# A causal attention block with a ternary gate on one core: the output projection in three float32r products, and a new order of all engines

## The chip, the core and the metric

The kernel runs on one core of a Trainium2 chip. The metric is device time in microseconds of one execution; lower is better. Engines are named as in the profile: PE (TensorE, matrix products and transposes), PEld (its weight loads), DVE (VectorE), ACT (ScalarE), POOL (GpSimd) and SP (SyncE, which here only issues DMAs).

## The reference

For 1024 tokens of width 512, 32 heads of 16 that share 8 heads of keys and values, all in float32:

```python
xn = layernorm(x)
q, k, v = rope(xn @ Wq), rope(xn @ Wk), xn @ Wv
scores = q @ k.T / 4, causal mask
s = softmax(scores) @ v @ Wo
g = silu(xn @ ternary(weight).T)       # per 128 inputs of a row: sign * mean |w|, 0 where small
out = x + s * g
```

## The kernel before, in words

All of it is written in raw instructions with semaphores. Five strings, one for each engine (`ORDER`), say in which order an engine takes its steps; a letter is a step, and `LETTERS` says which. Each engine walks its string and waits inside a step for what the step needs. The strings were found by a search outside the kernel. `UNIT` gives to each product that needs a large piece of PSUM one of three units of two banks (`UNITS`), `MISC_BANK` is one bank for transposes, gate and output products, `ACC_BANK` collects the values.

The work goes in 16 blocks: 8 groups of heads in the first half of the tokens (b = 0), then the same 8 in the second half. The steps, by their letters on PE:

- `x`, `p`, `q`, `k`: a tile of 128 tokens is turned (L803), projected to q, k and v (`project`, L824: 512 and 256 columns for each of four chunks of the input, f32), rotated on DVE and summed on POOL, and q and k are turned again. K goes through PE as a float32r product with the identity (L845). q and k are each split into a high float32r part and the rest, and lie stacked in 48 rows, so that one float32r product gives a nearly exact score.
- `M`: scores for the row maxima (`score_for_max`, L856), always two heads at a time in two halves of the rows. DVE reduces them (`maximum`, L706 off the diagonal, L711 on it).
- `r`: the maxima, split in two by POOL (`split`), are turned, copied by ACT and sent through DRAM into two more rows of the stacked q.
- `S`: scores less the maximum (L874), ACT's exponential (L608), on the diagonal a mask by POOL (`mask`, L537).
- `V`: values (L890, f32, four heads in four column groups of 32), four times two instructions for a step.
- `b`: the sums are turned back (`turn_back`, L898) and divided by DVE (L726, L729) into `attn`.
- `w`, `l`: the ternary weight is turned (L810), and `linear` (L907) gives the gate, ACT's tanh and DVE's product put it over the normalised input in `xnT`.
- `m`, `o`: `merge` (L922) turns a tile of `attn`, ACT copies it into `attnT` (L629), and `project_out` (L934) multiplies one chunk of 128 of it by `w_out`, in f32. `PARTS` lists 12 parts: four tiles of four chunks, four of three, and for these the last chunk as a part of its own (the tail, from `TAIL` on, in banks of their own). DVE's `finish` (L741) takes the gate in, and `add` adds x: on POOL (L544) for the first eight parts, on DVE (L748) for the tail.
- `z`: `keep` (L795), products of zeros whose result nobody reads; `KEEP` says how many each of them makes.

An f32 product is two instructions on PE, a float32r product one. The lines of the weights:

```python
w_qkv = sb("w_qkv", [P, DC, QKV])      # Wq, Wk, Wv; Wo takes the first 512 of each row later
w_out = w_qkv[:, :, 0:D]
```

## Time and profile before

| what | value |
|---|---|
| median of 3 runs | 346.37 us (346.3 to 348.51) |
| the profiled execution | 350.19 us |
| its span, first to last instruction | 348.5 us |
| mean granted clock of PE over the span | 0.98 |
| busy: PE, DVE, ACT, POOL | 334.7, 261.5, 200.9, 81.6 us |

The profile is of one execution, so its durations are compared with its own time. A matmul's duration in the trace goes from its start to its last result, and the next starts before that; the cost of one in a run is read from start to start, or from pieces of the chain of waits, which have no overlap. The granted clock is 1.00 at 2.4 GHz and 0.50 at 1.2 GHz.

### The profile page before, as it was taken

How to read it: one execution, taken by the hardware profiler on the slowest of the kernel's cores; microseconds unless marked ns; L12 is line 12 of the kernel's file. 1: busy time of each engine (PE TensorE's matmuls, PEld its weight loads, DVE VectorE, ACT ScalarE, POOL GpSimd, SP SyncE). 2: the span in 40 equal slices, each digit the busy share in tenths (PEclk: the TensorE clock that was granted, in tenths of full speed). 3: DMA queues.
4: the chain of work that ended last, by engine and by line, in shares of the span. 5: the costliest groups of instructions: out<-in, count | busy, mean ns of one | idle time of the engine just before them, and what ended most of it. 6: DMA issues, size and time to landing. Idle time of an engine off the chain costs nothing.

```text
span 348.5 us, 6543 instructions
## 1 busy us (share of the span) xinstructions
PE 334.7 (96%) x2114; PEld 164.9 (47%) x2114; DVE 261.5 (75%) x733; ACT 200.9 (58%) x282; POOL 81.6 (23%) x131
## 2 busy tenths in 40 slices
PE   7999998998999999999999999999999999999983
PEld 7566677564344453444434444434344343443431
DVE  1788797788488879998998899998989987501016
ACT  3456523128456765345666674856757578998710
POOL 3033525223223322103201102105022020420421
PEclk9999999899599999999999999999999999999999
DMA  8710154000216222302200002113201201040003
GB/s 267 252 37 3 18 97 68 3 6 1 49 33 218 39 47 49 52 1 49 39 10 4 3 0 51 23 28 55 87 0 28 53 3 36 0 157 0 2 0 120
DMA packets 11967, 17.32 MB, mean 50 GB/s; under 512 B 2400, under 2 KB 4192, under 8 KB 11936
## 3 DMA queue, kind: packets, MB, share of 16 engines
q1 hardware_dynamic: 10592, 16.26, 19.4%
q10 hardware_dynamic: 1344, 0.66, 0.6%
q8 instruction: 18, 0.29, 0.3%
q14 instruction: 13, 0.11, 0.1%
HBM read 8.26 MB, written 2.36 MB: 30 GB/s over the span
## 4 chain that ended last, share of the span: by engine, by line
PE 83%; issue 8%; ACT 3%; DVE 2%; POOL 2%; POOLq 0%; DVEq 0%; ACTq 0%
PE bank L890 18%; PE bank L856 15%; PE bank L874 13%; PE bank L824 13%; PE bank L907 10%; PE bank L934 5%; PE bank L795 3%; PE bank L845 2%; PE bank L898 2%; ACT probs L608 1%; DVE bank L711 1%; POOL x_ring L544 1%; PE bank L803 1%; PE bank L865 1%; PE bank L833 1%
## 5 line engine op out<-in xcount | busy, mean ns | idle before, releaser
L608 ACT ACTIVATE probs<-bank 128x1024 f32<-128x1024 f32 (+2 forms) x160 | 145.6, 938 | 66.3 <-PE bank L874 65.5
L711 DVE CUSTOM_DVE_ANT_0 bank<-bank,causal 128x128 f32<-128x128 f32 (+3 forms) x256 | 118.4, 522 | 24.6 <-PE bank L856 24.1
L706 DVE TENSOR_REDUCE m_neg<-bank 128x2 f32<-128x1024 f32 x64 | 77.1, 1223 | 8.4 <-PE bank L856 7.8
L890 PE MATMUL bank<-probs,v_all 128*32 128x512 f32 (+3 forms) x768 | 78.0, 499 | 0.0
L537 POOL TENSOR_SCALAR_AFFINE_SELECT probs<-probs 128x512 f32<-128x512 f32 x64 | 40.5, 636 | 158.4 <-ACT probs L608 158.4
L856 PE MATMUL bank<-kst,qst 48*128 48x512 f32 (+3 forms) x384 | 67.3, 393 | 2.8 <-ACT probs L608 1.3
L874 PE MATMUL bank<-qst,kst 50*128 50x512 f32 (+3 forms) x384 | 67.8, 393 | 1.6 <-DVE m_neg L711 0.8
L874 PEld LDWEIGHTS bank<-qst,kst 50*128 50x128 f32 x384 | 35.5, 189 | 44.8 <-issue 42.5
L856 PEld LDWEIGHTS bank<-kst,qst 48*128 48x128 f32 x384 | 34.8, 187 | 43.5 <-issue 40.7
L824 PE MATMUL bank<-w_qkv,xnT 128*128 128x256 f32 (+1 forms) x128 | 47.2, 506 | 0.9 <-ACT xnT L568 0.9
L711 DVE DVE_READ_ACCUMULATOR2_ANT m_neg<- 128x1 f32 x256 | 36.3, 142 | 0.0
L907 PE MATMUL bank<-w_linT,xnT 128*128 128x512 f32 x64 | 35.0, 657 | 0.0
L934 PE MATMUL bank<-w_qkv,attnT 128*128 128x512 f32 x64 | 32.6, 621 | 0.9 <-DVE attn L729 0.9
L824 PEld LDWEIGHTS bank<-w_qkv,xnT 128*128 128x128 f32 x128 | 23.4, 196 | 14.0 <-issue 11.0
L890 PEld LDWEIGHTS bank<-probs,v_all 128*32 128x32 f32 x768 | 17.5, 108 | 26.1 <-issue 22.4
L741 DVE SCALAR_TENSOR_TENSOR gated<-bank,xnT 128x512 f32<-128x512 f32 x12 | 8.2, 688 | 26.4 <-PE bank L934 25.9
L508 POOL TENSOR_TENSOR roped<-rope_a,rope_b 128x640 f32<-128x640 f32 x8 | 13.0, 1620 | 38.9 <-DVE rope_b L682 38.9
L934 PEld LDWEIGHTS bank<-w_qkv,attnT 128*128 128x128 f32 x64 | 10.4, 189 | 11.8 <-issue 10.6
L907 PEld LDWEIGHTS bank<-w_linT,xnT 128*128 128x128 f32 x64 | 10.8, 196 | 10.4 <-issue 9.7
L599 ACT ACTIVATE kst<-bank 128x1024 fp32r<-128x1024 f32 x8 | 8.2, 1022 | 9.0 <-PE bank L845 9.0
L795 PE MATMUL bank<-drained 64*128 64x128 f32 (+1 forms) x66 | 10.9, 338 | 1.1 <-DVE drained L751 1.1
L618 ACT ACTIVATE drained<-bank 128x512 f32<-128x512 f32 x16 | 9.5, 593 | 4.1 <-PE bank L890 4.1
(67 smaller groups left out, 222.1 us busy)
## 6 DMA issues: line engine op xcount, KB each, us to landing
x_ring<-L_attn_x SPq DMA_DIRECT2D x16, 256.0 KB, 2.9
qst<-q_high SPq DMA_DIRECT2D x64, 64.0 KB, 2.3
qst<-q_low SPq DMA_DIRECT2D x32, 64.0 KB, 2.3
out<-x_ring SPq DMA_DIRECT2D x8, 256.0 KB, 2.1
w_qkv<-L_attn_Wq SPq DMA_DIRECT2D x4, 256.0 KB, 5.5
probs<-L_ffn_weight SPq DMA_DIRECT2D x1, 1024.0 KB, 8.9
w_qkv<-L_attn_Wo SPq DMA_DIRECT2D x1, 1024.0 KB, 5.3
qst<-m_home SPq DMA_DIRECT2D x32, 8.0 KB
```

The costliest lines, as they stand in the source:

```text
L508: pool.tensor_tensor(roped[:, t % 2, :], rope_a[:, :], rope_b[:, :], ALU.add).then_inc(roped_done, 1)
L537: pool.affine_select(out=p, in_=p, compare_op=ALU.is_ge, fill=0.0, base=0, pattern=[[0, HG], [1, P]], channel_multiplier=-1).then_inc(mask ...
L608: act.activation(to, pair_view(b, p, w), ACT.Exp, scale=SM_SCALE).then_inc(exp_done, 1)
L706: dve.tensor_reduce(to, pair_view(b, p, w), AX.X, ALU.max, negate=True).then_inc(max_taken, 1)
L711: last = dve.tensor_tensor_reduce(scores, scores, causal[:, W - w:W], -1.0, -LOWEST, ALU.add, ALU.min, accum_out=to[:, i, r:r + 1])
L795: pe.matmul(bank[:, ACC_BANK, 0:P], drained[rows, 0:P], drained[rows, 0:P], start=True, stop=True)
L824: last = pe.matmul(bank[:, dst, 0:hi - lo], xnT[:, c, t * P:(t + 1) * P], w, start=(c == 0), stop=(c == DC - 1))
L856: last = pe.matmul(bank[:, b + r, i * w:(i + 1) * w], qst[rows, buf, q, s % SPAN * P:(s % SPAN + 1) * P], kst[rows, g, h * W:h * W + w], s ...
L874: last = pe.matmul(bank[:, b + r, i * w:(i + 1) * w], kst[rows, g, kt * P:(kt + 1) * P], qst[rows, buf, q, W - w:W], start=True, stop=True)
L890: last = pe.matmul(bank[j * 2 * HD:(j + 1) * 2 * HD, ACC_BANK, W - w:W], v_all[:, g, kt, :], probs[:, r % PROBS, j, W - w:W], start=(kt == ...
L907: last = pe.matmul(bank[:, MISC_BANK, :], xnT[:, c, t * P:(t + 1) * P], w_linT[:, c, :], start=(c == 0), stop=(c == DC - 1))
L934: last = pe.matmul(bank[:, out_bank(k), :], attnT[:, k % 2, (c - lo) * P:(c - lo + 1) * P], w_out[:, c, :], start=(c == lo), stop=(c == hi ...
```

## The change

Three things. The output projection is split: POOL writes, for each of the four chunks of Wo, a rounded high part (`w_out_high`) and the rest (`w_out_low`), both float32r (`wo_split`); ACT's copy of the turned tile becomes its high part `attnT_high`, and a new step of DVE (`merge_low`) takes the rest of it, `attnT_low`, from the bank. `project_out` then makes three float32r products, high by high, high by low and low by high, in place of one in f32, and the first of them waits for all four chunks of Wo to be split. The semaphore `merge_copied`, for which PE waits, now comes from DVE's step. `KEEP` has one entry: the products of zeros at the start stay and the other two groups, of 8 and 10 products (16 and 18 instructions), go. And the five strings and `UNIT` are other ones.

```diff
-KEEP = (15, 8, 10,)
+KEEP = (15,)
...
+    "DVE": {"l": "merge", "m": "moments", "i": "invert", "R": "rotate", "k": "k_rest", "q": "q_rest",
...
+    "POOL": {"W": "wo_split", "r": "rope_sum", "s": "split", "k": "mask", "q": "quantise", "a": "add"},
...
-    "SP": "ffffllllsslslsxwxlslslssllslsslslloxxsslxsosooxxxoooo",
+    "SP": "ffffllllssxxlslslslswlssllxxssllsloslsossoxxoxxoooo",
...
+        w_qkv_home = nc.sbuf_base
         w_qkv = sb("w_qkv", [P, DC, QKV])
+        w_out_low = nc.alloc_sbuf_tensor_at("w_out_low", [P, DC, QKV], F32R, offset=w_qkv_home)
...
-        attnT = nc.alloc_sbuf_tensor_at("attnT", [P, 2, D], F32, offset=early)
-        gated = nc.alloc_sbuf_tensor_at("gated", [P, 2, D], F32, offset=early + 2 * D * 4)
+        attnT_high = nc.alloc_sbuf_tensor_at("attnT_high", [P, 2, D], F32R, offset=early)
+        attnT_low = nc.alloc_sbuf_tensor_at("attnT_low", [P, 2, D], F32R, offset=early + 2 * D * 4)
+        gated = nc.alloc_sbuf_tensor_at("gated", [P, 2, D], F32, offset=early + 4 * D * 4)
+        w_out_high = nc.alloc_sbuf_tensor_at("w_out_high", [P, DC - 1, D], F32R, offset=early + 6 * D * 4)
...
+        def out_high(c):
+            if c < DC - 1:
+                return halves(w_out_high[:, c, :])
+            return w_out_low[:, 0:2, D:QKV]
+
+        def halves(ap):
+            return ap.rearrange("p (i n) -> p i n", i=2)
...
+            def wo_split(c):
+                if c == 0:
+                    pool.wait_ge(wout_in, 16)
+                    pool.wait_ge(q_turned, NT)
+                    pool.wait_ge(k_turned, NT)
+                whole = halves(w_out[:, c, :])
+                pool.tensor_copy(out_high(c), whole).then_inc(wout_high, 1)
+                pool.wait_ge(wout_high, c + 1)
+                pool.tensor_tensor(halves(w_out_low[:, c, 0:D]), whole, out_high(c), ALU.subtract).then_inc(wout_split, 1)
...
-                act.activation(attnT[:, k % 2, 0:n], bank[:, merge_bank(k), 0:n], ACT.Copy).then_inc(merge_copied, 1)
+                act.activation(attnT_high[:, k % 2, 0:n], bank[:, merge_bank(k), 0:n], ACT.Copy).then_inc(merge_high, 1)
...
+            def merge_low(k):
+                dve.wait_ge(merge_high, k + 1)
+                n = (PARTS[k][2] - PARTS[k][1]) * P
+                dve.tensor_tensor(attnT_low[:, k % 2, 0:n], bank[:, merge_bank(k), 0:n], attnT_high[:, k % 2, 0:n],
+                                  ALU.subtract).then_inc(merge_copied, 1)
...
-                        pe.wait_ge(wout_in, 16)
+                        pe.wait_ge(wout_split, DC)
...
-                last = pe.matmul(bank[:, out_bank(k), :], attnT[:, k % 2, (c - lo) * P:(c - lo + 1) * P], w_out[:, c, :],
-                                 start=(c == lo), stop=(c == hi - 1))
+                high, low = (a[:, k % 2, (c - lo) * P:(c - lo + 1) * P] for a in (attnT_high, attnT_low))
+                w_high, w_low = out_high(c), halves(w_out_low[:, c, 0:D])
+                for i, (a, w) in enumerate(((high, w_high), (high, w_low), (low, w_high))):
+                    last = pe.matmul(bank[:, out_bank(k), :], a, w, start=(c == lo and i == 0),
+                                     stop=(c == hi - 1 and i == 2))
```

How the instructions stand now, at three places. First PE from the first products for the maxima to the projections of the sixth and seventh tile (`kst,qst` is a maximum step, `drained` the zeros, `w_qkv,xnT` a projection, `ident_r,k_parts` the turn of K, `ident,probs` that of the ternary weight); before:

```order
L833 MATMUL bank<-ident,roped 128x128 x4
L795 MATMUL bank<-drained 128x128 x8
L845 MATMUL bank<-ident_r,k_parts 128x128 x8
L856 MATMUL bank<-kst,qst 128x384 x2
L795 MATMUL bank<-drained 128x128 x10
L856 MATMUL bank<-kst,qst 128x384 x2
L856 MATMUL bank<-kst,qst 128x512 x2
L810 MATMUL bank<-ident,probs 128x128 x4
L856 MATMUL bank<-kst,qst 128x512 x2
L845 MATMUL bank<-ident_r,k_parts 128x128 x8
L856 MATMUL bank<-kst,qst 128x128 x4
L856 MATMUL bank<-kst,qst 128x256 x4
```

The same place of the changed kernel:

```order
L868 MATMUL bank<-ident,roped 128x128 x4
L891 MATMUL bank<-kst,qst 128x384 x2
L880 MATMUL bank<-ident_r,k_parts 128x128 x8
L891 MATMUL bank<-kst,qst 128x384 x2
L891 MATMUL bank<-kst,qst 128x512 x4
L845 MATMUL bank<-ident,probs 128x128 x4
L880 MATMUL bank<-ident_r,k_parts 128x128 x8
L868 MATMUL bank<-ident,roped 128x128 x4
L891 MATMUL bank<-kst,qst 128x128 x4
L891 MATMUL bank<-kst,qst 128x256 x4
L859 MATMUL bank<-w_qkv,xnT 128x512
```

Both groups of zeros are gone, a maximum stands ahead of the turn of K, and the next turn of q stands ahead of two maxima. Second, the end of DVE's program (`attn` is the last division, `gated` a `finish`, `x_ring` an `add`); before:

```order
L729 TENSOR_TENSOR attn<-bank,rden 128x4x64
L741 SCALAR_TENSOR_TENSOR gated<-bank,xnT 128x512 x3
L748 TENSOR_TENSOR x_ring<-gated,x_ring 128x512 x2
L741 SCALAR_TENSOR_TENSOR gated<-bank,xnT 128x512 x2
L748 TENSOR_TENSOR x_ring<-gated,x_ring 128x512 x2
```

and in the changed kernel:

```order
L758 TENSOR_TENSOR attn<-bank,rden 128x4x64
L769 TENSOR_TENSOR attnT_low<-bank,attnT_high 128x128
L776 SCALAR_TENSOR_TENSOR gated<-bank,xnT 128x512
L769 TENSOR_TENSOR attnT_low<-bank,attnT_high 128x128
L776 SCALAR_TENSOR_TENSOR gated<-bank,xnT 128x512
L769 TENSOR_TENSOR attnT_low<-bank,attnT_high 128x128
L783 TENSOR_TENSOR x_ring<-gated,x_ring 128x512
L776 SCALAR_TENSOR_TENSOR gated<-bank,xnT 128x512
L769 TENSOR_TENSOR attnT_low<-bank,attnT_high 128x128
L783 TENSOR_TENSOR x_ring<-gated,x_ring 128x512
L776 SCALAR_TENSOR_TENSOR gated<-bank,xnT 128x512 x2
L783 TENSOR_TENSOR x_ring<-gated,x_ring 128x512 x2
```

Four subtractions of 128 columns now stand between the finishes, one of them behind the first add. Third, POOL in the middle, where Wo is split (`AFFINE_SELECT` is a mask, `m_parts` the split of the maxima), which before had masks and splits of maxima alone; in the changed kernel:

```order
L566 AFFINE_SELECT probs<-probs 128x4x128 x4
L558 CAST w_out_high<-w_qkv 128x512
L560 TENSOR_TENSOR w_out_low<-w_qkv,w_out_high 128x512
L558 CAST w_out_high<-w_qkv 128x512
L560 TENSOR_TENSOR w_out_low<-w_qkv,w_out_high 128x512
L547 CAST m_parts<-m_join 128x2x8
L549 TENSOR_TENSOR m_parts<-m_join,m_parts 128x2x8
L566 AFFINE_SELECT probs<-probs 128x4x128 x4
```

Two of the four pairs stand here together ahead of a split of the maxima; the first pair stands some eleven masks earlier, the last four masks later.

## Rows read from the trace of the kernel before

**Rows 1.** The page: busy time by engine, granted clock by slices, chain by engine.

```profile
PE 334.7 (96%) x2114; PEld 164.9 (47%) x2114; DVE 261.5 (75%) x733; ACT 200.9 (58%) x282; POOL 81.6 (23%) x131
...
PEclk9999999899599999999999999999999999999999
...
PE 83%; issue 8%; ACT 3%; DVE 2%; POOL 2%; POOLq 0%; DVEq 0%; ACTq 0%
```

**Rows 2.** Busy time by stage, with the granted clock (PEclk).

```profile
core 0: us, PE busy (x) PEld busy (x) DVE busy (x) ACT busy (x) POOL busy (x), PEclk, DMA share, GB/s
...
52.00:61.70 9.70, 8.66 (x66) 6.94 (x65) 7.72 (x31) 3.70 (x7) 5.16 (x6) 1.00 0.39 64
61.70:65.10 3.40, 3.40 (x6) 1.69 (x5) 2.60 (x11) 0.32 (x1) 1.33 (x2) 0.50 0.00 0
...
82.20:85.60 3.40, 2.46 (x22) 1.25 (x20) 2.83 (x17) 3.16 (x5) 1.00 (x3) 1.00 0.00 0
85.60:95.90 10.30, 10.30 (x39) 4.01 (x37) 4.89 (x17) 4.61 (x7) 2.54 (x4) 0.50 0.25 41
96.00:303.00 207.00, 204.89 (x1437) 90.05 (x1436) 181.84 (x499) 132.25 (x167) 42.25 (x81) 1.00 0.18 38
303.00:331.00 28.00, 27.84 (x185) 11.16 (x183) 2.75 (x6) 24.21 (x31) 6.34 (x9) 1.00 0.15 49
```

**Rows 3.** Chain of waits in order of time: start us, us, what.

```profile
16.38 2.58 PE bank L824 x8
...
34.95 0.84 PE bank L845 x8
...
50.33 1.98 PE bank L795 x16
...
53.72 2.01 PE bank L795 x18
...
61.38 4.48 PE bank L824 x8
...
90.27 2.00 PE bank L907 x2
...
106.30 1.05 PE bank L907 x2
...
143.85 2.77 PE bank L907 x6
...
210.19 1.91 PE bank L934 x4
```

**Rows 4.** PE in order of time at 217 us: start us, us, what.

```profile
217.70 0.50 PE L856 MATMUL bank<-kst,qst 48*128 48x512 f32 x2
218.00 0.42 PE L874 MATMUL bank<-qst,kst 50*128 50x512 f32 x2
```

**Rows 5.** Groups of instructions: count, busy us, mean ns, idle before.

```profile
L824 PEld LDWEIGHTS bank<-w_qkv,xnT 128*128 128x128 f32 x128 | 23.4, 196 | 14.0 <-issue 11.0 <-ACT xnT L568 1.6
...
L694 DVE TENSOR_TENSOR q_low<-bank,q_high 128x512 fp32r<-128x512 f32 x8 | 5.5, 689 | 1.3 <-ACT q_high L592 1.3
...
L537 POOL TENSOR_SCALAR_AFFINE_SELECT probs<-probs 128x512 f32<-128x512 f32 x64 | 40.5, 636 | 158.4 <-ACT probs L608 158.4
...
L512 POOL TENSOR_TENSOR probs<-probs 128x512 f32<-128x512 f32 x4 | 5.2, 1301 | 3.7 <-DVE probs L665 3.7
```

**Rows 6.** DVE in order of time at 53 us; in brackets the idle time before.

```profile
53.76 0.57 DVE L711 CUSTOM_DVE_ANT_0 bank<-bank,causal 128x384 f32<-128x384 f32 x1 [1.25 <-PE bank L856]
...
56.17 0.57 DVE L711 CUSTOM_DVE_ANT_0 bank<-bank,causal 128x384 f32<-128x384 f32 x1 [0.72 <-PE bank L856]
```

**Rows 7.** DVE in order of time at the end.

```profile
341.57 0.69 DVE L741 SCALAR_TENSOR_TENSOR gated<-bank,xnT 128x512 f32<-128x512 f32 x1 [0.48 <-POOL x_ring L544]
...
344.58 1.28 DVE L748 TENSOR_TENSOR x_ring<-gated,x_ring 128x512 f32<-128x512 f32 x2
```

More of the change, by code:

```diff
@@ L113 @@
            "q": "q_out", "r": "rows", "D": "drain", "w": "w_out", "m": "merge", "E": "score", "g": "gate"},
-    "DVE": {"m": "moments", "i": "invert", "R": "rotate", "k": "k_rest", "q": "q_rest", "c": "scales",
-           "s": "signs", "M": "max", "j": "join", "b": "back", "g": "gate", "f": "finish", "a": "add"},
-    "POOL": {"r": "rope_sum", "s": "split", "k": "mask", "q": "quantise", "a": "add"},
+    "DVE": {"l": "merge", "m": "moments", "i": "invert", "R": "rotate", "k": "k_rest", "q": "q_rest",
+           "c": "scales", "s": "signs", "M": "max", "j": "join", "b": "back", "g": "gate", "f": "finish",
+           "a": "add"},
+    "POOL": {"W": "wo_split", "r": "rope_sum", "s": "split", "k": "mask", "q": "quantise", "a": "add"},
     "SP": {"f": "fetch", "l": "load", "s": "store", "w": "w_fetch", "x": "x_again", "o": "write"},
@@ new lines @@
+    "ACT": "dnxdddnnxdnxndxddsxnxnnqvvxxskqvqvksqskkvsqkvswkqrwwvrqswkvEEEqEEErEEEEDEgEErEEEEEDsgrEEEDEEErDEkEEE"
+           "ErEEEgEEErEDgEEEDEgEEEErEEEDgEEEEEDgEErEEEEEEEEEEEEDEgEEmEErEEEEEEEErEDmEEEEEEEEEEEErEEEDEmEEEEEEEEE"
+           "rEDmEEEEEEEEEEEEEDEEEEErEEEEEEEEEEDEEErEmEEEEEEEEEEmDEEEEEEmEEEEEEmDmmmm",
+    "DVE": "mimmiimmiRimmiimciRqskRsqkRqskqksRMMkRMqMkMMMqMMMMMRMMqkMRMMMMqMMMMMMMMgMMbMMMMgMMkMMbMMMMbMbMMMMMMM"
+           "gMMMMMMMgMbMMMMMgjMbMMMMMMMMMgMbMMMMMMjgMMMMbMMMMMMMMMjMgMMlMMMbMMMMMMjfMMMMMlMMMbMMMMMMjMMfMMMMMMMl"
+           "MMbMMMjMMfMMMMMlMMbMMMMMMMjMMMMMfMMMMMbMMbjlflbflflblflflaflaffaa",
@@ new lines @@
+    "POOL": "rrrqrqqqrrssrrkskkkkkkskskkkkskkkkkskkkskWkkkkkkkskkkkWWskkkksWkkkskkkkksaakskkkkakkkskkkkskakkkakkk"
+            "kaaa",
+    "SP": "ffffllllssxxlslslslslswlssllxxssllsloslsossoxxoxxoooo",
+}
+UNIT = ("1201220101022021021201221210110120120210212101201120101201201201021201021202101021021021201201021020"
+        "1201202120102121002120102102012012010120120120120120102120102012021021202102012102101202011202110210"
+        "2102012010210121201202102102101201201201021201201202102102012012012010210120212012010201210201210210"
+        "201201210120120121021010102102102121")
@@ L186, in sequences @@
         "DVE": {
+            "merge": of_parts,
             "moments": of_tiles,
@@ L201, in sequences @@
         "POOL": {
+            "wo_split": of_chunks,
             "rope_sum": of_tiles,
@@ L545, in add @@
                                    ALU.add).then_inc(summed, 1)
-            walk("POOL", {"rope_sum": rope_sum, "quantise": quantise, "split": split, "mask": mask, "add": add})
+            walk("POOL", {"wo_split": wo_split, "rope_sum": rope_sum, "quantise": quantise, "split": split, "mask": mask, "add": add})
         @block.scalar
```

32 lines of the change are left out of this document (11 added, 21 removed).

## Prediction

> **What bounds the kernel now.** I read the page first, then a table by stage, then the chain of waits in order of time, then single stretches of TensorE (PE) and VectorE (DVE). The page has PE busy for 96% of the span, and the chain that ended last lies on PE for 83% of it, with DVE at 2% and ScalarE (ACT) at 3% [rows 1]. PE's busy share is no measure of peak, so the table by stage counts for more. From 96 to 303 us, where maxima, scores, values, gate products and the first output products are interleaved, PE is busy 204.9 of 207 us and DVE 181.8, that is 88% [rows 2]. So PE is first and DVE is second with little room: work taken from PE there turns into time, up to what DVE leaves. Ahead of it, from 52 to 96 us, PE has less to do: of 9.7 us between 52 and 61.7 it is busy 8.66, and part of that is zeros; between 82.2 and 85.6 it is busy 2.46 of 3.4 us. Right behind each of these two thin stretches the granted clock stands at 0.50, the lower level of 1.2 GHz, for 3.4 us and for 10.3 us [rows 2]. Elsewhere the rows have 1.00, which is 2.4 GHz.
>
> The durations come from one profiled execution of 350.19 us, span 348.5 us and 1.7 us around it. The median of the runs is 346.37 us, 3.8 us or 1.1% less. I make the sum against the profiled execution and take the same number of microseconds from the median.
>
> **The output products.** An output product of one chunk is 512 columns in f32, and PE runs it as two instructions. In the chain two instructions of this kind take 1.05 us and six take 2.77 us, so four more cost 1.72, 0.43 us each; the four of L934 at 210 us take 1.91 [rows 3]. One chunk is 0.86 us of PE. There are 16 + 12 + 4 = 32 chunks (64 instructions).
>
> In its place come three float32r instructions of 512 columns over 128 rows. No row of before shows exactly that. The bounds: the projections interleave instructions of 512 and 256 columns, each with its own weight load, and eight of them take 2.58 us, which is 4 x 0.43 + 4 x 0.215 [rows 3]; an instruction that streams as many column passes as one float32r product of 512 columns (half of 0.43) costs 0.215 us. The float32r pairs of 48 and 50 rows, 512 columns, start 0.30 us apart with a new operand loaded in between [rows 4]. A float32r pass that took two steps a column would be 0.43, and the pairs exclude that for their shape. The one float32r product over all 128 rows, the turn of K, takes 0.84 us for eight of 128 columns, 0.105 each [rows 3], which could be the load or the stream. I take 0.215, the row with full weight loads, and keep 0.30 and 0.43 as ends. A chunk is then 0.645 us, 0.215 less.
>
> What is hidden by whom: each of the three products has its own load, and 0.215 holds only if loads stay beneath streaming. The rows show that they can: 128 loads of the projections have a mean of 196 ns [rows 5] and yet a 256-column instruction costs no more than 0.215. The Trainium skill, in "TensorE: Matmul & The Clock Gate", section "The mechanism", says that a weight load overlaps matmuls under way only when its row group differs. By that rule the 96 loads, in place of 64, would each stand bare between full-height products; the projections' rows disagree, and no run here shows it for float32r.
>
> Of 32 chunks the last four (the tail parts) end on another chain, below. So 28 x 0.215 = 6.0 us off PE. Twelve of the 28 come behind the last maximum, where ACT is busy 24.2 of 28 us [rows 2]; the 2.6 us that they give fit into the 3.8 us that ACT leaves, so I count them whole.
>
> **What the split adds.** ACT's copy keeps its size. DVE gets 12 subtractions that read a bank and an SBUF tile, as the remainder of q does at 689 ns for 512 columns [rows 5]. By the order four of them, of 512 columns, lie before DVE's last maximum: 4 x 0.69 = 2.8 us in a stage where DVE has 25 us left. Behind DVE's subtraction stand the maxima that free PE's banks. Bounds 0 and 2.8; DVE is idle 12% of that stage, so most of it finds room, and I take 0.5 us. The four of 384 columns come when DVE has almost nothing to do.
>
> GpSimd (POOL) gets four copies and four subtractions of 512 columns. Its 512-column operations on two tiles take 1.30 us [rows 5], so a pair is some 2.6 us and all of it 10.4. Queued behind a pair are masks (0.64 us each) and once the split of a row maximum; PE's value products wait for the mask. POOL is busy 42 of 207 us there [rows 2], and that idle time hides the pairs: I take 0. If a mask were late each time the price is 4 x 2.6 = 10.4 us at most; a gain is not to be had from it. The first output product now waits for all four, and in the new order the fourth stands well ahead of POOL's first add.
>
> **The zeros.** The two inner groups go: 16 and 18 instructions, 1.98 and 2.01 us of the chain [rows 3], 4.0 us. They run while PE has little else, so their end isn't the gain. Behind each, the next maximum reaches DVE late: DVE waits 1.25 us at 53.8 and 0.72 us at 56.2 for PE's product L856 [rows 6], and both products stood behind zeros. Next late is DVE itself. So 2.0 us; ends 0 and 4.0, and below nothing by way of the clock.
>
> **The clock.** In the stretches at 0.50, eight instructions of the projection take 4.48 us against 2.58, and two of the gate product 2.00 against 1.05, twice [rows 3]: 3.8 us, with the scores and values between them about 5 us (an estimate). The new order still has its first scores, exponentials and maxima at this place with no long product among them; before the first gate product PE now has eight score steps and four value steps, against seven and two. So a fall can come again. The first thin stretch loses its zeros; in exchange six maximum steps stand between the turn of q and the next four projections there, seven before. I take half back, 2.5 us. Ends: all 5 gained, or as much as the rival below lost.
>
> **The tail.** From the last add of POOL on, DVE sets the end: it waits 0.48 us for POOL's add at 341.57 and then runs without a gap, adds at 344.58 last [rows 7], then the write. The new order puts the subtraction of the last part into this run: a 128-column one, about 0.3 us (an estimate: 0.69 us for 512 columns, a quarter of the columns and a fixed part). With one transpose more ahead of the last full part, 0.4 us. The last four chunks therefore bring nothing; the three of the part before do.
>
> The sum: -6.0 + 0.5 + 0 - 2.0 - 2.5 + 0.4 = **-9.6 us**: 350.2 becomes 340.6 in a profiled execution, and the median 346.4 becomes **336.8**. PE's other steps keep their number: 160 maxima, 160 scores, 96 values, so the switches between kinds of products cost the same.
>
> **The rivals.**
> First, DVE takes over the middle stage. For it: 88% busy, and 2.8 us more work. Against it: it waits for PE there, not PE for it (2% of the chain). If the 16 chunks before the last maximum buy nothing and the 2.8 us count in full, with the clock's falls as before: 2.8 - 2.6 (12 chunks) - 2.0 + 0.4 = -1.4, that is 345.0.
>
> Second, slower: the granted clock stays at 0.50 for longer. Its place is 52 to 96 us, where the zeros went and the thin stretches lie. Price by the rows: 5 us lost in 13.7 us at the lower level, 0.37 us for each. Without the clock's term the sum is -7.1; slower by 1% needs +3.5, so 10.6 us lost beyond before's, some 29 us more at 0.50. It turns the sum from 19 us more. With 30 us more, which is all that is left of the 44: 346.4 - 7.1 + 11.1 = 350.4. For it: the clock fell twice here although PE was busy for most of each thin stretch. Against it: most of these 44 us hold long projections at 1.00 in the table.
>
> Third, slower too: the full-height float32r products take 0.43. 28 x (1.29 - 0.86) = +12.0, in place of -6.0: 354.8. The break-even of the whole sum is at 0.33 us a product. Against it are the pairs at 0.30 [rows 4].
>
> Fourth, the weight load of each product stays bare in front of it, as the turn of K with 0.105 for 128 columns may show [rows 3]: a product costs 0.215 + 0.105 = 0.32, three 0.96 against 0.86: 28 x 0.10 = +2.8 in place of -6.0, and 346.4 - 0.8 = 345.6. Against it are the projections at 0.215 [rows 3, 5]. It is what the rule of the Trainium skill quoted above ("TensorE: Matmul & The Clock Gate", "The mechanism") would do here.
>
> That the change doesn't do what it says would be the clock falling just as long: 339.3, inside the forecast.
>
> **How the numbers follow.** This kernel's measurement tells about 1% from no change: 342.9 and 349.8 are the bounds. Forecast 0.73, with its own range 331 to 342; DVE 0.12; clock 0.07; pace 0.03; loads 0.05. The forecast lies below 342.9 but for a small part (0.71), and a third of DVE's case too (0.04): faster 0.76 with a little of the loads' case. Within 1%: the rest of DVE and loads and the forecast's edge, 0.15. Slower: clock and pace, less the clock's mild cases, 0.09. The range: below, all ends together are -6.0 - 4.0 - 5.0 + 0.4, 331.8, and a better order could add 1; above, it takes in DVE's case and that of bare loads: 331 to 345.5.
>
> **What would show it.** Right: the line of the output products has 96 instructions that start 0.215 us apart within a run; DVE waits less for the products of the maxima near 50 to 60 us; the same steps between the first gate product and the last maximum take less, and DVE's share there rises to about 90%; the stretches at 0.50 sum to some 7 us. Wrong: starts 0.3 us apart or more (pace or loads); DVE without idle time and PE waiting for it; stretches at 0.50 longer than 14 us; value products that wait for masks behind POOL's pairs.

## The result, and the profile after

The changed kernel takes 360.63 us, the median of 4 runs from 357.27 to 361.79; the kernel before, beside it, 347.44 us over 4 runs. The ratio is 1.036, with an interval from 1.027 to 1.045. The forecast was 336.8 us with a range from 331 to 345.5: wrong in sign, and outside the range. The profiled execution took 359.72 us with a span of 357.9, so 9.4 us more span than before. An execution that took over 1.5% more than the fastest of the same kernel enters no median and no ratio in this text.

First the page of the changed kernel, the lines that answer to [rows 1]: busy time, granted clock by slices, chain by engine.

```profile
PE 334.4 (93%) x2110; PEld 169.9 (47%) x2110; DVE 269.6 (75%) x745; ACT 201.6 (56%) x282; POOL 90.0 (25%) x139
...
PEclk9999997896699978999999999999999999999998
...
PE 85%; DVE 7%; issue 3%; ACT 3%; DVEq 0%; ACTq 0%
```

PE has the same busy time as before, 334.4 us against 334.7, over a span that is 9.4 us longer: what was added is time in which PE waits, and part of its busy time is at the lower clock. DVE's share of the chain went from 2 to 7%. The clock line dips in three places, before in two.

The table by stage of the changed kernel, in answer to [rows 2]. Its steps stand later than before, so the windows follow the clock's stretches and the stages, not the same microseconds.

```profile
core 0: us, PE busy (x) PEld busy (x) DVE busy (x) ACT busy (x) POOL busy (x), PEclk, DMA share, GB/s
52.00:58.50 6.50, 5.22 (x33) 3.62 (x32) 6.38 (x22) 3.11 (x6) 1.54 (x1) 1.00 0.62 103
58.50:65.30 6.80, 6.80 (x23) 4.44 (x23) 5.14 (x24) 1.51 (x2) 0.42 (x2) 0.50 0.12 20
82.40:96.10 13.70, 12.66 (x69) 6.41 (x69) 7.18 (x32) 8.23 (x11) 3.04 (x7) 0.50 0.19 31
96.00:126.00 30.00, 28.39 (x217) 12.73 (x215) 25.56 (x106) 17.32 (x26) 8.57 (x18) 1.00 0.21 36
126.00:130.30 4.30, 2.47 (x21) 1.85 (x20) 2.71 (x10) 1.89 (x3) 0.00 (x0) 0.98 0.35 61
130.30:137.20 6.90, 6.90 (x39) 3.69 (x37) 3.16 (x15) 4.13 (x6) 2.33 (x5) 0.52 0.01 3
...
160.00:310.00 150.00, 146.83 (x1005) 65.14 (x1005) 134.12 (x321) 95.18 (x114) 30.55 (x53) 1.00 0.13 25
310.00:340.00 30.00, 29.58 (x223) 14.29 (x223) 5.76 (x14) 25.92 (x33) 7.07 (x11) 1.00 0.16 54
```

Three things are to be seen. The stretches at the lower level, 1.2 GHz, sum to 6.8 + 13.7 + 6.9 = 27.4 us, against 3.4 + 10.3 = 13.7 before [rows 2]; the prediction had them fall to some 7. Each sum is of one execution, but the mean clocks of all runs point the same way: 0.954 to 0.967 for the changed kernel, 0.971 to 0.991 for the kernel before. One is new, at 130 us, in a stage that ran at 1.00 in the profile of before; ahead of it PE is busy 2.47 of 4.3 us. And between 160 and 310 us, where the clock is whole, PE is idle 3.2 of 150 us, where before it was idle 2.1 of 207.

The chain of waits of the changed kernel, the pieces that answer to [rows 3]: start us, us, what.

```profile
61.37 4.75 PE bank L859 x8
...
95.21 1.48 PE bank L942 x2
...
220.38 0.89 PE bank L972 x3
...
225.50 2.27 PE bank L972 x9
```

L859 is the projection, L942 the gate product, L972 the output product. Eight projections in the first stretch at 0.50 take 4.75 us, against 2.58 at the full clock [rows 3], and two gate products 1.48 at the end of the second, against 1.05. The output chunk can be read from the last two lines: nine products less three are two chunks, (2.27 - 0.89) / 2 = 0.69 us a chunk, against 0.86 before [rows 3]. That is 0.23 us a product; the prediction took 0.215.

PE of the changed kernel in order of time within one such run of products, in answer to [rows 4]; and the groups by line, in answer to [rows 5].

```profile
225.77 0.39 PE L972 MATMUL bank<-w_out_low,attnT_high 128*128 128x512 f32 x1
226.00 0.39 PE L972 MATMUL bank<-w_out_high,attnT_low 128*128 128x512 f32 x1
226.23 0.40 PE L972 MATMUL bank<-w_out_high,attnT_high 128*128 128x512 f32 x1
```

```profile
L925 PE MATMUL bank<-probs,v_all 128*32 128x512 f32 (+3 forms) x768 | 79.5, 512 | 0.0
...
L972 PEld LDWEIGHTS bank<-w_out_high,attnT_low 128*128 128x128 f32 x24 | 4.5, 188 | 1.1
L560 POOL TENSOR_TENSOR w_out_low<-w_qkv,w_out_high 128x512 fp32r<-128x512 f32 x3 | 3.8, 1283 | 0.2
...
L558 POOL CAST w_out_high<-w_qkv 128x512 fp32r<-128x512 f32 x3 | 1.8, 612 | 3.9 <-DMA w_qkv<-L_attn_Wo 3.9
```

The products start 0.23 us apart although each has a weight load of 188 ns: the loads stay beneath the streaming. The value products (L925) have no idle time before them, so no mask behind POOL's pairs is late. A pair on POOL is 0.61 + 1.28 = 1.9 us, below the 2.6 estimated.

To see where the 9.4 us came from I use marks that both kernels pass: the first and the last start of one line. Before, the row maxima and the gate products:

```profile
L711 DVE CUSTOM_DVE_ANT_0 bank<-bank,causal x256: 286/512/734, 48.4 to 301.0; 128x128 f32<-128x128 f32 x32, 128x256 f32<-128x256 f32 x32, 128x384 f32<-128x384 f32 x32, 128x512 f32<-128x512 f32 x32
L907 PE MATMUL bank<-w_linT,xnT x64: 592/592/1222, 90.2 to 198.2; 128*128 128x512 f32 x64
```

And in the changed kernel:

```profile
L740 DVE CUSTOM_DVE_ANT_0 bank<-bank,causal x256: 289/514/734, 50.2 to 313.1; 128x128 f32<-128x128 f32 x32, 128x256 f32<-128x256 f32 x32, 128x384 f32<-128x384 f32 x32, 128x512 f32<-128x512 f32 x32
L942 PE MATMUL bank<-w_linT,xnT x64: 592/592/1117, 95.1 to 209.3; 128*128 128x512 f32 x64
```

Each row gives shortest, median and longest duration in ns and then the first and last start in us. Cut at these marks, the spans are, in us:

```
                 to first max  to first gate  to last gate  to last max  to the end   span  clock
before               48.4          41.8          108.0         102.8        47.5      348.5  0.980
changed              50.2          44.9          114.2         103.8        44.8      357.9  0.958
difference           +1.8          +3.1           +6.2          +1.0        -2.7       +9.4
```

The marks don't bound quite the same steps. In the new order two maxima and two scores more stand ahead of the last gate product, some 1.2 us at about 0.3 us a step (an estimate from [rows 4]), and three value steps stand ahead of the last maximum that stood behind it before, 1.4 us (shown further down). So of the +6.2 some 5 are a loss, and of the -2.7 some 1.3 are a gain. Only the last part got shorter; there, 12 of the 28 chunks are projected. The loss lies in the parts before, above all between the first and the last gate product.

DVE at the end, in answer to [rows 7]: start us, us, then in brackets the idle time before it.

```profile
350.10 0.28 DVE L769 TENSOR_TENSOR attnT_low<-bank,attnT_high 128x128 fp32r<-128x128 f32 x1
350.85 0.69 DVE L783 TENSOR_TENSOR x_ring<-gated,x_ring 128x512 f32<-128x512 f32 x1 [0.47 <-POOL x_ring L573]
...
354.06 1.28 DVE L783 TENSOR_TENSOR x_ring<-gated,x_ring 128x512 f32<-128x512 f32 x2
```

The wait for POOL's add is the same 0.47 us, and a subtraction of 128 columns costs 0.28, as estimated. The tail isn't where the time went.

### The profile page after: what moved, and what is told of

The parts are those of the page before. It is cut to its first block, busy times and chain, and to the rows that moved or that the text cites. A ratio compares the mean times of both kernels' runs of the same rounds, so it can differ in the third digit from the quotient of the medians.

```text
span 357.9 us, 6556 instructions
## 1 busy us (share of the span) xinstructions
PE 334.4 (93%) x2110; PEld 169.9 (47%) x2110; DVE 269.6 (75%) x745; ACT 201.6 (56%) x282; POOL 90.0 (25%) x139
## 4 chain that ended last, share of the span: by engine, by line
PE 85%; DVE 7%; issue 3%; ACT 3%; DVEq 0%; ACTq 0%
PE bank L925 20%; PE bank L891 15%; PE bank L909 13%; PE bank L859 12%; PE bank L942 9%; PE bank L972 6%; DVE bank L740 3%; ACT probs L637 2%; PE bank L933 2%; PE bank L830 2%; PE bank L880 2%; PE bank L957 1%; PE bank L838 1%; PE bank L868 1%; DVE m_neg L740 1%
## 5 line engine op out<-in xcount | busy, mean ns | idle before, releaser
L925 PE MATMUL bank<-probs,v_all 128*32 128x512 f32 (+3 forms) x768 | 79.5, 512 | 0.0
L891 PE MATMUL bank<-kst,qst 48*128 48x512 f32 (+3 forms) x384 | 69.5, 406 | 6.8 <-DVE m_neg L740 3.0
L891 PEld LDWEIGHTS bank<-kst,qst 48*128 48x128 f32 x384 | 35.6, 195 | 50.7 <-issue 48.7
L859 PE MATMUL bank<-w_qkv,xnT 128*128 128x256 f32 (+1 forms) x128 | 47.4, 509 | 0.7 <-ACT xnT L597 0.7
L942 PE MATMUL bank<-w_linT,xnT 128*128 128x512 f32 x64 | 34.0, 636 | 0.1
L859 PEld LDWEIGHTS bank<-w_qkv,xnT 128*128 128x128 f32 x128 | 23.6, 198 | 15.9 <-issue 13.7
L925 PEld LDWEIGHTS bank<-probs,v_all 128*32 128x32 f32 x768 | 18.2, 111 | 26.8 <-issue 22.7
L769 DVE TENSOR_TENSOR attnT_low<-bank,attnT_high 128x512 fp32r<-128x512 f32 (+2 forms) x12 | 6.1, 508 | 13.0 <-ACT attnT_high L658 13.0
L972 PE MATMUL bank<-w_out_low,attnT_high 128*128 128x512 f32 x40 | 14.9, 405 | 1.0 <-DVE attnT_low L769 1.0
L942 PEld LDWEIGHTS bank<-w_linT,xnT 128*128 128x128 f32 x64 | 10.5, 192 | 10.4 <-issue 10.0
L647 ACT ACTIVATE drained<-bank 128x512 f32<-128x512 f32 x16 | 9.6, 597 | 8.7 <-PE bank L933 5.3
L880 PE MATMUL bank<-ident_r,k_parts 128*128 128x128 f32 x64 | 9.2, 289 | 2.7 <-DVE k_parts L718 2.6
L933 PE MATMUL bank<-ident,drained 128*128 128x128 f32 x64 | 10.8, 294 | 0.8 <-ACT drained L647 0.7
```

What stands on the lines that cost most here:

```text
L859: last = pe.matmul(bank[:, dst, 0:hi - lo], xnT[:, c, t * P:(t + 1) * P], w, start=(c == 0), stop=(c == DC - 1))
L880: last = pe.matmul(banks_flat[:, at:at + P], both, ident_r[:, :], start=True, stop=True)
L891: last = pe.matmul(bank[:, b + r, i * w:(i + 1) * w], qst[rows, buf, q, s % SPAN * P:(s % SPAN + 1) * P], kst[rows, g, h * W:h * W + w], s ...
L925: last = pe.matmul(bank[j * 2 * HD:(j + 1) * 2 * HD, ACC_BANK, W - w:W], v_all[:, g, kt, :], probs[:, r % PROBS, j, W - w:W], start=(kt == ...
L933: last = pe.transpose(bank[:, MISC_BANK, i * P:(i + 1) * P], drained[:, i * P:(i + 1) * P], ident[:, :])
L942: last = pe.matmul(bank[:, MISC_BANK, :], xnT[:, c, t * P:(t + 1) * P], w_linT[:, c, :], start=(c == 0), stop=(c == DC - 1))
```

## The experiments

Each kernel ran beside the kernel before on the same chip. Times are medians, with the ratio to before and its interval; the clock is that of the profiled execution.

### Which part of the change costs: products or order

The change has three parts that can be taken apart: the order of the steps, the split, the zeros. Four kernels take them one at a time. The first is the kernel before without the two inner groups of zeros.

```diff
-KEEP = (15, 8, 10,)
+KEEP = (15,)
```

> The order and the f32 output products of before, only the two inner groups of zeros left out. If the zeros are the cause of the loss (theory Z): the first stretch at 0.50 begins some 3 us earlier and lasts about twice its 3.4 us, and the time is 5 to 10 us above before. If the new order is the cause (theory O) or the split (theory S): within 2 us of before, 344 to 349 us.

Measured: 349.07 us, 0.9988 (0.9921 to 1.0055), clock 0.968. DVE there, in answer to [rows 6], and the table by stage:

```profile
51.78 0.57 DVE L717 CUSTOM_DVE_ANT_0 bank<-bank,causal 128x384 f32<-128x384 f32 x1 [0.17 <-PE bank L862]
...
53.79 0.57 DVE L717 CUSTOM_DVE_ANT_0 bank<-bank,causal 128x384 f32<-128x384 f32 x1 [0.33 <-PE bank L862]
```

```profile
52.50:62.70 10.20, 9.05 (x34) 6.14 (x35) 9.53 (x37) 3.04 (x6) 5.68 (x7) 0.50 0.25 41
...
83.20:93.40 10.20, 10.20 (x45) 3.73 (x41) 4.66 (x18) 4.43 (x7) 2.49 (x6) 0.50 0.25 40
```

The step was seen rightly as far as it went: DVE's waits of 1.25 and 0.72 us [rows 6] are down to 0.17 and 0.33, 1.5 us. But the lower clock now stands from 52.5 to 62.7 us in place of 61.7 to 65.1, 20.4 us in all against 13.7 in the two profiled executions, and takes it back.

Second, the old order and the old zeros, with the split: DVE's and POOL's steps of the changed kernel put into the old rows.

```diff
-            last = pe.matmul(bank[:, out_bank(k), :], attnT[:, k % 2, (c - lo) * P:(c - lo + 1) * P], w_out[:, c, :],
+            for i, (a, w) in enumerate(((high, w_high), (high, w_low), (low, w_high))):
+                last = pe.matmul(bank[:, out_bank(k), :], a, w, start=(c == lo and i == 0),
```

> The order and the zeros of before, with the output projection split: the subtractions of DVE put into its old string where ACT's copies ended in the trace of before, the four pairs of POOL behind the same masks as in the changed kernel. Theory O (the new order loses, the split gains): 3 to 6 us below before, 341 to 344 us. Theory S (DVE's subtractions and the longer wait eat more than PE gains): 350 us or more. Theory Z: as O.

Measured: 348.6 us, 0.9995 (0.9933 to 1.0058), clock 0.981. That lies between what the two theories expected. The split alone brings nothing that can be measured, though its products are faster.

Third, the new order with f32 products and without the split, zeros left out as in the changed kernel.

```diff
-            for i, (a, w) in enumerate(((high, w_high), (high, w_low), (low, w_high))):
+            last = pe.matmul(bank[:, out_bank(k), :], attnT[:, k % 2, (c - lo) * P:(c - lo + 1) * P], w_out[:, c, :],
```

> The new order with the output projection of before: no steps of POOL or DVE for the split, f32 products, no inner zeros. Theory O: as slow as the changed kernel or slower by what the split gains, 358 to 366 us, with 27 us or so at 0.50. Theory S: near before, 345 to 350 us. Theory Z: 352 to 358 us.

Measured: 364.7 us, 1.0422 (1.0346 to 1.0498), clock 0.953. So the order alone is 4.2% slower, no less than the whole change. Whether the split gives some of it back isn't clear: the intervals of 1.0422 and 1.036 overlap.

Fourth, the changed kernel with the two groups of zeros put back ahead of the same two turns of K.

```diff
-KEEP = (15,)
+KEEP = (15, 8, 10,)
```

> The changed kernel with the two groups of zeros put back ahead of the same two turns of K as before. Theory Z: back to 350 us or less, with the first stretch at 0.50 gone or halved. Theory O: less than 4 us better than the changed kernel, 354 to 362 us, since the stalls near 40 us and 128 us stay. Theory S: no change beyond 3 us.

Measured: 361.68 us, 1.036 (1.0277 to 1.0443), clock 0.963, the ratio of the changed kernel itself. The missing zeros aren't the cause.

### Where in the order the loss lies

Four kernels run one order up to a point and the other behind it. Each engine takes the steps that it had begun at the point, about 100 or 200 us (103 and 213 in the new order), in the first order, and what is left in the second. The two orders have not always done the same steps by then, so up to eight steps of a row near the seam stand as in neither. All have f32 products, and the zeros of the order that they begin with. The diffs show PE's row at the seam.

```diff
-"SVVSMMllSMMVVrMSbSVVSMSlSMMlMSlMlMMVrSVS"
+"SVVSMMllSMVVMSMVVrSbSSMlMSSlMMllVMMrSSVM"
```

> f32 output products throughout. Every engine takes the steps that it had begun by 100 us in the trace of before, in the old order and with the old zeros, and all that is left in the new order. Theory E (the new order loses in the first stage alone: three quantise pairs of POOL ahead of two sums of the rotation, and the two thin stretches at 0.50): within 3 us of before. Theory M (the loss is spread over the stages: by 100 us 4 to 6 us, by 205 us 10, by the end 15): 8 to 11 us above before.

Old to 100 us, then new: 360.82 us, 1.0399 (1.0332 to 1.0466), clock 0.973.

```diff
-"lMSlMMSlSMVVMSMVVrSbSSMlMSSlMMllVMMrSSVM"
+"lMSlMMSlSMMVVrMSbSVVSMSlSMMlMSlMlMMVrSVS"
```

> The other way: the steps begun by 103 us in the trace of the new order without split come in the new order, the rest in the old one; f32 products, no inner zeros. Theory E: 12 to 16 us above before. Theory M: 4 to 6 us above before.

New to 103 us, then old: 352.91 us, 1.016 (1.0108 to 1.0212), clock 0.962.

```diff
-"SlSMlSMVMSSVMSMmSMVMSMVrSbSMMooMSMoSMoMS"
+"SlSMlSMVMSMMSSmMVSSMVrMSMbSVMMSoMSVMMSVM"
```

> As the first of these, cut at 200 us of the trace of before. Theory M: 5 to 6 us above before, lost behind 200 us where no stretch stands at 0.50. If the loss hangs on the clock alone (theory C): within 2 us of before, since the new order's falls of the clock all lie before 140 us.

Old to 200 us, then new: 352.73 us, 1.015 (1.0084 to 1.0217), clock 0.984.

```diff
-"lMMSllMMSVSmMVSSMVrMSMbSVMMSoMSVMMSVMSoo"
+"lMMSllMMSVVSmSMVMSMVrSbSMMooMSMoSMoMSVSM"
```

> As the second, cut at 213 us of the trace of the new order without split. Theory M: 9 to 10 us above before. Theory C: all of it, 14 to 16 us.

New to 213 us, then old: 360.56 us, 1.0346 (1.0274 to 1.0417), clock 0.953.

The loss is spread over the whole kernel. Cut at 100 us, the new order costs 1.6% ahead of the cut and 4.0% behind it; cut at 200 us, 3.5% and 1.5%. Both sums are more than the 4.2% of the whole order, so the parts don't add exactly (what a seam costs by itself was not tried), but the intervals of all four lie above 1. The last part has no fall of the clock: in the kernel with the new order from 200 us on, the marks are 195.8 for the last gate product and 304.3 for the last maximum, 108.5 us at a clock of 1.00, where before takes 102.8:

```profile
L717 DVE CUSTOM_DVE_ANT_0 bank<-bank,causal x256: 283/511/734, 47.6 to 304.3; 128x128 f32<-128x128 f32 x32, 128x256 f32<-128x256 f32 x32, 128x384 f32<-128x384 f32 x32, 128x512 f32<-128x512 f32 x32
L913 PE MATMUL bank<-w_linT,xnT x64: 592/592/697, 88.8 to 195.8; 128*128 128x512 f32 x64
```

What PE waited for there (engine, line, waited for, us, times, longest), first the kernel before from 200 to 303 us:

```profile
PE bank L856 <- ACT probs L608: 0.4, 2, 0.2
```

then the kernel with the new order from 200 us on, from 200 to 309 us:

```profile
PE bank L862 <- ACT probs L614: 1.4, 3, 1.0
PE bank L880 <- DVE m_neg L717: 1.0, 3, 0.4
PE bank L862 <- DVE m_neg L712: 0.5, 2, 0.3
```

L862 is the maximum's product and L880 the score's. PE waits 2.9 us for exponentials and maxima to free the banks that it writes next, 0.4 of it behind the last maximum, against 0.4. That names 2.1 of the 5.7 us. Another part is no loss but moved work: three value steps (24 instructions) that stood behind the last maximum now stand ahead of it. PE around the last maximum, before:

```profile
299.86 0.50 PE L856 MATMUL bank<-kst,qst 48*128 48x512 f32 x2
300.29 1.50 PE L890 MATMUL bank<-probs,v_all 128*32 128x384 f32 x24
```

and with the new order from 200 us on:

```profile
301.70 1.50 PE L896 MATMUL bank<-probs,v_all 128*32 128x384 f32 x24
303.13 0.51 PE L862 MATMUL bank<-kst,qst 48*128 48x512 f32 x2
```

From start to start they take 303.13 - 301.70 = 1.43 us. So the part loses 4.3 us, of which 2.1 are listed waits; the other 2.2 are in no wait that the view lists, and their place was not found.

### Single places of the new order

The new fall at 130 us has a visible stall ahead of it. PE and ACT of the changed kernel in order of time:

```profile
127.69 0.62 PE L933 MATMUL bank<-ident,drained 128*128 128x128 f32 x4
130.06 0.74 PE L909 MATMUL bank<-qst,kst 50*128 50x512 f32 x2 [1.75 <-ACT probs L637]
```

```profile
128.41 0.60 ACT L647 ACTIVATE drained<-bank 128x512 f32<-128x512 f32 x1 [4.06 <-PE bank L933]
128.90 1.02 ACT L637 ACTIVATE probs<-bank 128x1024 f32<-128x1024 f32 x1
```

Each row has start us, us, engine, line and, in brackets, the idle time ahead of it. ACT is idle 4.06 us, because the next thing in its row is a drain (L647) that waits for PE's turn back (L933); the exponential that would free PE's bank stands behind the drain. The experiment swaps the two in ACT's row.

```diff
-"EDEEErDEkEEEEr"
+"EDEEErEDkEEEEr"
```

> The changed kernel with one swap in ACT's string: the first exponential of the fifth block, whose scores are there at 126.5 us, comes ahead of the copy of the fourth block's value sums, which waits for PE until 128.4 us. If an order that lets PE stand still starts a fall of the clock (theory C): the stretch at 0.50 from 130 us on goes, and 3 to 5 us with it. If the stall is only moved: within 1 us of the changed kernel.

Measured: 360.41 us, 1.0328 (1.0259 to 1.0397), clock 0.957: no better than the changed kernel. PE then waits for the next step of ACT, and in the profiled execution the fall comes at the same place and lasts longer:

```profile
129.72 0.59 PE L915 MATMUL bank<-qst,kst 50*128 50x384 f32 x2 [1.08 <-ACT kst L634]
```

```profile
129.90:140.10 10.20, 10.20 (x39) 4.58 (x38) 4.55 (x24) 3.75 (x6) 2.90 (x6) 0.50 0.17 27
```

Nor is a fall in this stage peculiar to the new order. The kernel with the old order up to 200 us has one there:

```profile
124.90:128.30 3.40, 3.40 (x19) 1.46 (x19) 1.30 (x11) 1.55 (x3) 1.27 (x2) 0.50 0.02 5
```

So has the old order with f32 products and DVE's subtractions (below), for 3.4 us from 124.1 on, at 0.51. What sets off the fall at 130 us was not shown; the stall ahead of it is one candidate.

Second, PE's longest wait near 40 us, which I had put down to POOL's steps standing ahead of a rope sum. The first 14 steps of POOL go back to the old order.

```diff
-"rrrqrqqqrrssrrk"
+"rrrqrqrrqsqsrrk"
```

> The changed kernel with the first 14 steps of POOL in the old order, so that three quantise steps no longer stand ahead of the fifth sum of the rotation. PE's idle 2.3 us at 40 us, where it waits for the rest of K, goes. Theory E: 2 to 3 us less than the changed kernel. If that time is hidden by DVE later: within 1 us.

Measured: 361.79 us, 1.0331 (1.0269 to 1.0394), clock 0.958. A miss: the wait that I meant to remove is still there in full.

```profile
42.48 1.97 PE L886 MATMUL bank<-ident_r,k_parts 128*128 128x128 f32 x8 [2.31 <-DVE k_parts L724]
```

It is 2.31 us at 42.44 in the changed kernel too. The trace of DVE shows why POOL doesn't matter: K's remainder (1.26 us, from 41.16) stands behind two steps of the ternary weight, 1.26 and 1.75 us, that begin at 38.31. That it is these two was not tried.

Third, SP alone in the old order, all else in the new, f32 products.

```diff
-"ffffllllssxxlslslslslswlssllxxssllsloslsossoxxoxxoooo"
+"ffffllllsslslsxwxlslslssllslsslslloxxsslxsosooxxxoooo"
```

> The new order with f32 products, SP alone in its old order (loads of q, stores of the maxima, loads of x). If a load ahead of a store holds up the maxima on their way through DRAM: 2 to 5 us below the new order without split, 359 to 362 us. Theory U (PE waits longer for the banks of scores and maxima because the four computing engines' orders fit each other less well than the old ones): within 2 us of it, 362 to 366 us.

Measured: 363.78 us, 1.0445 (1.039 to 1.05). The order of the DMAs isn't the cause. (The row of the changed kernel stands here in full; the diff ahead of the prediction lacks two letters of it.) The rows of PE, ACT and DVE can't be exchanged alone, because the engines would then wait for each other in a circle; that was not tried.

### What the split is worth without the order

The products of the split kernel in the old order are as fast as in the new, and yet nothing came of it. Two kernels take the two halves of the split apart. The first keeps f32 products and adds DVE's 12 subtractions alone, whose result nothing reads, with PE's product waiting for them as in the split.

```diff
-    act.activation(attnT[:, k % 2, 0:n], bank[:, merge_bank(k), 0:n], ACT.Copy).then_inc(merge_copied, 1)
+    act.activation(attnT[:, k % 2, 0:n], bank[:, merge_bank(k), 0:n], ACT.Copy).then_inc(merge_high, 1)
...
+    dve.tensor_tensor(attnT_low[:, k % 2, 0:n], bank[:, merge_bank(k), 0:n], attnT[:, k % 2, 0:n],
+                      ALU.subtract).then_inc(merge_copied, 1)
```

> Order, zeros and f32 output products of before; added are DVE's 12 subtractions alone, of the bank and ACT's copy into a tile that nobody reads, at the same places in DVE's string as in the old order with the split, and PE waits for them before an output product. Theory D (DVE's 2.8 us before the last maximum and the longer wait hand back what the split saves): 3 to 5 us above before. Theory P (the products themselves gain little: a pace of 0.23 to 0.33 us in place of 0.215): within 1 us of before.

Measured: 350.65 us against 348.54, 1.0068 (1.0027 to 1.011): +2.4 us.

The second has the split's three products but no subtraction: its third product takes the high part again in place of the low one, so its result is not the output asked for.

```diff
-    high, low = (a[:, k % 2, (c - lo) * P:(c - lo + 1) * P] for a in (attnT_high, attnT_low))
+    high, low = (a[:, k % 2, (c - lo) * P:(c - lo + 1) * P] for a in (attnT_high, attnT_high))
```

> The old order with three float32r products for each output chunk, but DVE's subtraction left out: the third product takes the high part again, and PE waits for ACT's copy alone. Work of PE and POOL is that of the split. Theory D: 4 to 6 us below before. Theory P: within 2 us of the old order with the whole split.

Measured: 345.91 us, 0.9889 (0.9828 to 0.9949), a gain of 3.9 us (1.8 to 6.0). So the products do buy about what they should, and the subtraction takes nearly all of it: 0.9995 with it, 0.9889 without, 3.7 us by the ratios (0.7 to 6.7 by the two intervals). The waits of PE in the split kernel with the old order:

```profile
PE bank L939 <- DVE attnT_low L775: 1.3, 1, 1.3
PE bank L978 <- DVE attnT_low L775: 1.3, 3, 0.5
```

and in the same kernel without the subtraction:

```profile
PE bank L938 <- ACT attnT_high L663: 0.7, 1, 0.7
```

The output products (L978) wait for DVE, and a turn back (L939) waits longer: 2.6 us against 0.7, half of the 3.7. All of these waits lie behind the last maximum, which stands at 298.1 us in the split kernel. What was one step between two products of PE, ACT's copy, is now two.

I then thought that the price was DVE's time ahead of the last maximum. The next kernel splits only the four parts that come behind the last maximum, where DVE is nearly idle, three chunks each; POOL splits Wo late; the full tiles and the tail stay f32.

```diff
+SPLIT = range(SPAN, TAIL)
...
-                act.activation(attnT_high[:, k % 2, 0:n], bank[:, merge_bank(k), 0:n], ACT.Copy).then_inc(merge_high, 1)
+                to, done = (attnT_high, merge_high) if k in SPLIT else (attnT, merge_copied)
+                act.activation(to[:, k % 2, 0:n], bank[:, merge_bank(k), 0:n], ACT.Copy).then_inc(done, 1)
```

> Order and zeros of before. Only the four parts of three chunks, whose turns come after the last maximum, take the three float32r products; the four full tiles and the tail stay in f32. POOL splits three chunks of Wo in one go at about 285 us, when the full tiles are done. DVE's four subtractions of 384 columns then fall where DVE is idle, none before the last maximum and none in the tail. Theory D (DVE's subtraction is what took the gain): 2 to 3 us below before, 12 chunks at 0.2 us. Theory P (the products gain little wherever they stand): within 1 us of before.

Measured over 12 runs: 349.99 us against 348.48, 1.0016 (0.9984 to 1.0047). That idea falls in its narrow form. Its waits:

```profile
PE bank L942 <- DVE attnT_low L778: 1.3, 1, 1.3
...
PE bank L989 <- DVE attnT_low L778: 0.9, 2, 0.5
```

Before, PE waits there for ACT's copy:

```profile
PE bank L898 <- ACT attnT L629: 0.7, 1, 0.7
```

Even with DVE idle, the longer way from PE's transpose over ACT and DVE back to PE makes it 2.2 us, 1.5 more, of the 2.0 that twelve chunks at 0.17 us give. The last kernel adds four idle products of 128 columns before and four behind the last turn back, since the split kernel in the old order has a fall of 3.4 us in the tail, at 334 us.

```diff
+            def idle_products():
+                for _ in range(4):
+                    pe.matmul(bank[:, SPAN - 1, 0:P], ident[:, :], ident[:, :], start=True, stop=True)
```

> The same with four idle products ahead of the last turn of the value sums and four behind it, in the two gaps in which PE waits for ACT and DVE near 334 us. If the clock falls there as it did in the old order with the whole split (0.50 from 333.8 us for 3.4 us): the fall goes, 1 to 2 us better than without them. If it doesn't fall there: no change, or up to 1 us slower, since they end later than the waits.

Measured over 12 runs: 347.17 us, 0.997 (0.9939 to 1.0001). No gain that is clear, and neither kernel of the two has a fall in its tail.

## Why the prediction was wrong

**The step that failed is one sentence behind the sum**: "PE's other steps keep their number: 160 maxima, 160 scores, 96 values, so the switches between kinds of products cost the same." The number of steps says nothing of when their banks come free. The new order was priced at nothing but its clock and its tail, and the kernel with the new order and f32 products is 4.2% slower, some 14.6 us. (Nor does the number of steps set the number of switches; but PE's row changes its letter 454 times in the new order against 467, so more switches are not what cost the time.) The table that I read (PE 204.9 of 207 us busy, DVE 88%) held the warning: with PE idle 1% in the old order, there was almost nothing to gain from another order in that stage and much to lose.

**The clock** (-2.5) had the wrong sign. The stretches at 0.50 went from 13.7 to 27.4 us in the profiled executions. By the prediction's own price, 0.37 us lost for each, that is +5.1 us instead of -2.5. The second rival gave this mechanism, and its place was half right: the two old falls came earlier and lasted longer, but the third, at 130 us, lies outside its 52 to 96 us (and a fall there is seen with the old order too). With 13.7 us more it stayed short of the 19 from which it turns the sum; the order's waits, which had no price, did the rest. What of the order's 14.6 us is the clock can be estimated. In the kernel with the new order and f32 products the mean clock leaves 2 x 0.047 x 363.7 = 34.2 us at 0.50, but the last stretch costs PE nothing, as PE has no product left:

```profile
360.30:363.70 3.40, 0.00 (x0) 0.00 (x0) 0.80 (x2) 0.00 (x0) 0.00 (x0) 0.51 0.41 155
```

Some 31 us are left, against 13.7 before. The 17 us more, at 0.33 us each as the runs of before have it (last section), are 5.6 us; the other 9 are then waits, of which only a part is named.

A page of the Trainium skill bears on the fall at 130 us. The trace shows PE busy 2.47 of 4.3 us ahead of it, with 1.75 us as the longest wait, and 0.52 behind it. The Trainium skill, in "TensorE: Matmul & The Clock Gate", section "A second HAM failure mode: psum-queue depth-cycling", tells of a kernel in which frequent brief idle times of PE between groups of products made the clock go up and down, with a cost in throughput. The trace agrees in that the clock falls here behind waits between products; that they are the cause was not shown.

**The output products** (-6.0) had the right mechanism and were a little too large: 0.23 us a product instead of 0.215, 0.69 us a chunk instead of 0.645, so 28 x 0.17 = 4.8 us. The rivals of 0.43 us a product and of bare loads are excluded by the starts 0.23 us apart with loads of 188 ns. That is also against the rule of the Trainium skill cited in the prediction ("TensorE: Matmul & The Clock Gate", "The mechanism"), by which each load would stand bare: the measurement decides. The same section of the Trainium skill names a load into the background weight buffer as one that PE pulls ahead too, so the prediction took the rule more narrowly than it stands; with that the starts agree.

**DVE's subtractions** (+0.5, bounds 0 and 2.8) were mis-sized: +2.4 us alone (0.9 to 3.8 by the interval), 3.7 us with the split. I had priced DVE's time in the middle, and that isn't where its waits are: the way PE to ACT to DVE to PE is longer, and PE waits for it behind the last maximum, even where DVE is idle. The prediction asked who waits behind the subtraction on DVE, but not who waits for its result. In the new order this may cost less: the part behind the last maximum is 44.8 us in the changed kernel and 46.7 in the new order with f32 products. The old order with the split takes 48.8 there, 47.5 without, but in that execution the split kernel has the fall of 3.4 us in this part.

**The zeros** (-2.0): the waits that they cost went, 1.5 us of DVE's; in the profiled execution the clock's stretches grew by 6.7 us, and the time stayed the same. This was the end "below nothing by way of the clock", which I held to be possible and not likely.

**POOL's pairs** (0) cost nothing, as said: no value product waits for a mask. **The tail** (+0.4): the subtraction of 0.28 us stands there as predicted. **DVE takes over**, the first rival, came partly: DVE is busy 89% from 160 to 310 us and 7% of the chain, and it waits for PE as PE waits for it.

The sum with what was measured: +14.6 (the order, with its clock and its missing zeros) - 4.8 (products) + 2.4 (subtractions) = +12.2, against 13.2 measured by the medians (360.63 - 347.44); with the 3.7 us of the subtractions in the split kernel it is +13.5. The order's term alone is uncertain by 2.6 us either way, so the agreement proves none of the small terms.

What stays open: why the banks come free later in the new order. The two orders have the same steps, and only 2.1 of the 4.3 us that the part between the last gate product and the last maximum loses stand in listed waits. The rows of the engines depend on each other, so no single row could be tried but SP's and the head of POOL's, and neither is the cause.

## What to carry to other kernels

Where two engines hand banks to each other and the bottleneck is busy 99%, a new order of the same steps isn't free until it is measured: run the order alone, without the other edits, before adding anything to it. A step put between a product and the product that reads its result is priced by the length of that way, not by the busy share of the engine that does it. And useless work that is dropped can lengthen the clock's lower stretches: here 1.5 us of waits went, the stretches grew from 13.7 to 20.4 us, and nothing was gained.

## What the hardware showed unexpectedly

The runs of one kernel differ largely by the time at the lower clock. Of the kernel before, at a mean granted clock of 0.991 a run took 346.16 us (2 runs), at 0.981 348.4 us (mean of 15 runs), at 0.972 350.55 us (mean of 8 runs). From the first to the last the time at 0.50 grows by 13.2 us (twice the missing clock times the span) and the run by 4.39: 0.33 us for each. Of the changed kernel it was 357.27 us at 0.967 and 361.67 at 0.954, 0.46 us for each. So a difference of 1% between kernels like these can be the clock alone. The mean clock is a rough measure of it, as it also counts stretches behind PE's last product: seven runs of the kernel before at 0.980 took 350.09 us (median), 1.6 us more than the median of the fifteen at 0.981.

A float32r product of 512 columns over 128 rows with its own weight load takes 0.23 us, and an f32 product of the same size, as two instructions, 0.86.
